# Weighting and summing the gathered expert rows of a two-layer network: on ScalarE and VectorE in place of VectorE and TensorE

### Which function is being tuned?

```python
probs = jax.nn.sigmoid(x @ router_w.T + expert_bias[None, :])
top_w, top_idx = jax.lax.top_k(probs, 8)
top_w = top_w / (jnp.sum(top_w, axis=-1, keepdims=True) + 1e-09) * 2.5
combine = zeros.at[jnp.arange(T)[:, None], top_idx].set(top_w)
h1 = jax.nn.silu(jnp.einsum('th,eih->eti', x, w_gate))
routed = jnp.einsum('eti,ehi->th', h1 * combine.T[:, :, None], w_down)
shared = jax.nn.silu(x @ w_gate_shared.T) @ w_down_shared.T
g = _silu(routed + shared)
x = x + s * g          # s: layer 1's attention
```

### Which lines change?

ScalarE waits for a tile's gathers and scales the eight rows of each token by their weights, in eight activations in place. VectorE sums the eight with one reduction into `acc`; the step `end` on VectorE adds the shared expert's output from PSUM, and ScalarE applies silu to that in SBUF. The products by the identity are gone, and the shared expert's product stands alone in one PSUM bank. The steps `weigh`, `finish` and `end` stand one slot later, and the last batch's `end` and `finish` stand in three parts of their own slots.

```diff
-    plan(base + w0, ("weigh", b, 0))
+    plan(base + w0 + 1, ("weigh", b, 0))
     if b:
-        plan(base + w0, ("finish", b - 1, 0))
+        plan(base + w0 + 1, ("finish", b - 1, 0))
...
-    plan(base + w3, ("weigh", b, 3), ("end", b, 0))
-plan(LAST_SLOT - 1, ("finish", NB - 1, 0))
+    plan(base + w3 + 1, ("weigh", b, 3))
+    if b < NB - 1:
+        plan(base + w3 + 1, ("end", b, 0))
+plan(PERIOD7 + 6, ("end", NB - 1, 0))
+plan(PERIOD7 + 7, ("end", NB - 1, 1), ("finish", NB - 1, 0))
+plan(PERIOD7 + 9, ("end", NB - 1, 2), ("finish", NB - 1, 1), ("finish", NB - 1, 2))
...
 TensorE
-            def d_weigh(b, t):
-                i = b * T + t
-                pe.wait_ge(two["w_ready"], i + 1)
-                for k in range(TOPK1):
-                    last = nc.tensor.matmul(ending(b, t)[:, t * D:(t + 1) * D], ident[:], y8[:, i % RG, k, :], start=False, stop=(k == TOPK1 - 1),
-                                            skip_group_check=True)
-                last.then_inc(two["y8_used"], 1)
...
 ScalarE
+            def d_weigh(b, t):
+                i = b * T + t
+                act.wait_ge(two[f"gath{i % RG}"], 16 * TOPK1 * (i // RG + 1))
+                for k in range(TOPK1):
+                    y = y8[:, i % RG, k, :]
+                    last = nc.scalar.activation(y, y, ACT.Copy, scale=w8all[:, b, t * TOPK1 + k:t * TOPK1 + k + 1])
+                last.then_inc(two["w_ready"], 1)
+
+            def d_end(b, part):
+                t0, t1, k = ends(b, part)
+                act.wait_ge(two["acc_ready"], k)
+                nc.scalar.activation(og[:, t0:t1, :], og[:, t0:t1, :], ACT.Silu).then_inc(two["g_ready"], 1)
...
 VectorE
             def d_weigh(b, t):
                 i = b * T + t
                 y = y8[:, i % RG, :, :]
-                dve.wait_ge(two[f"gath{i % RG}"], 16 * TOPK1 * (i // RG + 1))
-                nc.vector.tensor_tensor(y, y, w8all[:, b, t * TOPK1:(t + 1) * TOPK1].unsqueeze(2).broadcast_to([P, TOPK1, D]), ALU.mult)\
-                    .then_inc(two["w_ready"], 1)
+                dve.wait_ge(two["w_ready"], i + 1)
+                nc.vector.tensor_reduce(acc[:, t, :], y.rearrange("p k d -> p d k"), AX.X, ALU.add).then_inc(two["y8_used"], 1)
+
+            def d_end(b, part):
+                t0, t1, k = ends(b, part)
+                dve.wait_ge(two["y8_used"], b * T + t1)
+                dve.wait_ge(two["sh_ps"], b + 1)
+                if b:
+                    dve.wait_ge(two["out_stored"], 16 * b)
+                nc.vector.tensor_tensor(og[:, t0:t1, :], acc[:, t0:t1, :], A2[:, t0 * D:t1 * D].rearrange("p (t d) -> p t d", d=D), ALU.add)\
+                    .then_inc(two["acc_ready"], 1)
```

More of the change, by code:

```diff
@@ L200, with ends @@
 AFTER = {}
+def ends(b, part):
+    return (0, T, b + 1) if b < NB - 1 else (*ENDS[part], NB + part)
 def plan(slot, *items):
@@ L237 @@
         plan(base + w0, ("mix", c, 0))
-    plan(base + w1, ("weigh", b, 1))
+    plan(base + w1 + 1, ("weigh", b, 1))
     if more:
         plan(base + w1, ("mix", c, 2))
-    plan(base + w2, ("weigh", b, 2))
+    plan(base + w2 + 1, ("weigh", b, 2))
     if more:
@@ L380, in build @@
         XT, HP, HTP, A0, A1, A2 = U, B, ACC, X0, X1, V
-        def ending(b, t):
-            return A2 if b < NB - 1 or t < T // 2 else (A0, A1)[t % 2]
         sems = {n: (ctx.enter_context(nc.semaphore(n)), LINKS.get(n, per)) for n, per in PER_BATCH.items()}
@@ L558, in _ @@
                         load_end(b + 1)
-                if s - 5 in BASE[1:]:
-                    b = BASE.index(s - 5)
+                if s - 6 in BASE[1:]:
+                    b = BASE.index(s - 6)
                     store_out(b - 1, 0, T, b)
@@ L904, in d_shared_up @@
                 if b:
-                    pe.wait_ge(two["g_ready"], b)
+                    pe.wait_ge(two["acc_ready"], b)
                 nc.tensor.matmul(A2[0:INTER, :], wgs[:], xsh[:], start=True, stop=True).then_inc(two["sg_ps"], 1)
@@ L909, in d_shared_down @@
                 pe.wait_ge(two["sg_ready"], b + 1)
-                if b == NB - 1:
-                    pe.wait_ge(two["s1_ready"], NB)
                 for t in range(T):
-                    bank = ending(b, t)
-                    last = nc.tensor.matmul(bank[:, t * P:(t + 1) * P], sg[0:INTER, t * P:(t + 1) * P], wds[:],
-                                            start=(t == 0 or bank is not A2), stop=False, skip_group_check=True)
+                    last = nc.tensor.matmul(A2[:, t * P:(t + 1) * P], sg[0:INTER, t * P:(t + 1) * P], wds[:], start=True, stop=True)
                 last.then_inc(two["sh_ps"], 1)
-            def d_weigh(b, t):
-                i = b * T + t
-                pe.wait_ge(two["w_ready"], i + 1)
-                for k in range(TOPK1):
-                    last = nc.tensor.matmul(ending(b, t)[:, t * D:(t + 1) * D], ident[:], y8[:, i % RG, k, :], start=False, stop=(k == TOPK1 - 1),
-                                            skip_group_check=True)
-                last.then_inc(two["y8_used"], 1)
             steps2 = {n[2:]: f for n, f in locals().items() if n.startswith("d_")}
@@ L1707, in d_weigh, with d_finish @@
                 y = y8[:, i % RG, :, :]
-                dve.wait_ge(two[f"gath{i % RG}"], 16 * TOPK1 * (i // RG + 1))
-                nc.vector.tensor_tensor(y, y, w8all[:, b, t * TOPK1:(t + 1) * TOPK1].unsqueeze(2).broadcast_to([P, TOPK1, D]), ALU.mult)\
-                    .then_inc(two["w_ready"], 1)
-            def finish(b, t0, t1, k):
+                dve.wait_ge(two["w_ready"], i + 1)
[8 more added lines that the diff above has]
+                    .then_inc(two["acc_ready"], 1)
+            def d_finish(b, part):
+                t0, t1, k = ends(b, part)
+                dve.wait_ge(two["s1_ready"], b + 1)
+                dve.wait_ge(two["x1f_loaded"], 16 * (b + 1))
                 dve.wait_ge(two["g_ready"], k)
@@ L1717, in finish @@
                 nc.vector.tensor_tensor(o, o, x1f[:, t0:t1, :], ALU.add).then_inc(two["out_ready"], 1)
[L1719 to L1726, removed]
             steps2 = {n[2:]: f for n, f in locals().items() if n.startswith("d_")}
```

### Where does the old version spend its time?

One profiled execution on the slowest core, in us unless ns is written; L12 is line 12 of the kernel. 1 busy time (PEld: TensorE's weight loads), 2 busy tenths in 40 slices (PEclk: granted clock), 3 DMA queues, 4 the chain that ended last, 5 costly groups with the idle time before them and its releaser, 6 DMA issues. The chain is left out here.

```text
span 1391.0 us, 22616 instructions
## 1 busy us (share of the span) xinstructions
PE 1221.4 (88%) x7200; PEld 722.6 (52%) x7200; DVE 886.0 (64%) x2571; ACT 619.6 (45%) x1293; POOL 558.4 (40%) x574
## 2 busy tenths in 40 slices
PE   4999999998999999999979987898888897898943
PEld 2434443433433434344434365687777686786843
DVE  4546867868868768678677553626383764738551
ACT  1433323234223232333223275886657675586610
POOL 0000450540631622603505314316665655656664
PEclk9999999999999999999999999999899998999966
DMA  9952012012112121120178379757466564655521
GB/s 298 304 218 91 25 37 91 33 41 80 42 35 81 40 65 57 46 84 23 38 214 251 104 223 265 248 179 215 137 189 186 166 205 137 204 167 174 175 73 42
DMA packets 155822, 183.69 MB, mean 132 GB/s; under 512 B 16621, under 2 KB 104237, under 8 KB 155078
## 3 DMA queue, kind: packets, MB, share of 16 engines
q1 hardware_dynamic: 139334, 148.83, 33.6%
q0 software_dynamic: 16384, 33.59, 8.8%
HBM read 83.79 MB, written 98.57 MB: 131 GB/s over the span
## 5 line engine op out<-in xcount | busy, mean ns | idle before, releaser
L1190 POOL DMA_INDIRECT y<-y_rows,idxy x256 | 278.4, 1088 | 214.2 <-DMA y<-y_rows,idxy 98.8
L1154 POOL DMA_INDIRECT rows<-xn,idx x256 | 248.8, 972 | 86.1 <-issue 84.4
L1019 ACT ACTIVATE hs<-GY 128x512 f32<-128x512 f32 x176 | 104.9, 597 | 332.5 <-PE GY L762 332.3
L778 PE MATMUL ACC<-hs,wff 128*128 128x512 f32 x352 | 187.5, 622 | 0.0
L762 PE MATMUL GY<-xn0T,wff 128*128 128x512 f32 x352 | 185.7, 609 | 0.0
L1709 DVE TENSOR_TENSOR y<-y,w8all 128x1024 f32<-128x1024 f32 x32 | 39.2, 1224 | 160.8 <-DMA y<-y_rows,idxy 160.4
L1135 POOL TENSOR_TENSOR ppause<-neg_half 128x1 f32<-128x1 f32 x32 | 6.3, 198 | 279.8 <-DVE idx L1484 230.4
L812 PE MATMUL U<-ident,xg 128*128 128x128 f32 x576 | 93.5, 286 | 21.3 <-ACT xT L1035 17.7
L922 PE MATMUL V<-y,ident 128*128 128x128 f32 x480 | 73.2, 316 | 41.6 <-DVE y L1709 41.6
L1128 POOL TENSOR_TENSOR rs<-rs,neg_half 128x4 f32<-128x4 f32 x16 | 16.4, 1025 | 228.6 <-DVE rs L1228 228.6
L1541 DVE TENSOR_TENSOR hs<-hs,B 128x512 f32<-128x512 f32 x96 | 65.6, 683 | 64.5 <-PE B L768 35.2
(11 more groups left out here) (268 smaller groups left out, 2213.1 us busy)
## 6 DMA issues: line engine op xcount, KB each, us to landing
xg<-rows SPq DMA_DIRECT2D x144, 256.0 KB
y_rows<-ys SPq DMA_DIRECT2D x144, 256.0 KB
rows<-zero SPq DMA_DIRECT2D x2, 12288.0 KB, 47.1
rows<-zero SPq DMA_DIRECT2D x6, 2048.0 KB, 9.5
wd<-in_wd SPq DMA_DIRECT2D x1, 5120.0 KB, 24.9
wff<-in_w SPq DMA_DIRECT2D x3, 1408.0 KB, 8.7
rows<-xn,idx POOLq DMA_INDIRECT x256
y<-y_rows,idxy POOLq DMA_INDIRECT x256
```

Of the source, the lines that this page charges most:

```text
L778: nc.tensor.matmul(ACC[:, :], w2_0[:, v, :], hs[:, v % RH, :], start=(v == 0), stop=(v == U0 - 1))\
L1019: nc.scalar.activation(hs[:, u % RH, :], G[u % 2][:, :], ACT.Silu).then_inc(sem["silu_ready"], 1)
L1154: pool.indirect_dma_start(rows, bass.IndirectOffsetOnAxis(ap=idx[:, t * 8 + k:t * 8 + k + 1], axis=0), xn1[:, t, :], None)\
L1190: pool.indirect_dma_start(y8[:, i % RG, k, :], None, y_d[0:groups * Q * P, :], bass.IndirectOffsetOnAxis(ap=idxy[:, b, t * 8 + k:t * 8 + k ...
```

### How long did it take before?

| | |
|---|---|
| median of 3 runs | 1399.09 us (1389.68 to 1399.21) |
| profiled execution: time, span | 1392.86 us, 1391.0 us |
| TensorE, weight load | 1221.4 us (88%), 722.6 us (52%) |
| VectorE, ScalarE | 886.0 us (64%), 619.6 us (45%) |
| GpSimd | 558.4 us (40%) |
| mean granted TensorE clock | 0.956 |
| indirect gathers of `y8` (L1190) | 256, busy 278.4 us |

### What did the forecast say?

The prediction took GpSimd's gather chain as the bound from 934 us: 16 us gained there, of which TensorE's and ScalarE's chain, taken as even and 8 us ahead, lets about 8 to 10 through: 1388 us, range 1366 to 1413.

### Faster or slower?

Slower: a run takes 2.0% more time than it did.

The changed kernel takes 1423.67 us (median of 10 runs, 1415.42 to 1428.57) against 1394.82 us of the kernel before (10 runs): a ratio of 1.0203, 95% interval 1.0171 to 1.0234. It is slower by about 29 us, where 1388 us had been forecast. The profiled execution took 1431.2 us, with a span of 1429.3 us; it is a little above the ten.

A forecast was written before the change was run, and what follows sets the result against it.

The forecast's parts named there:

- GpSimd's chain of gathers sets the time, with TensorE's chain some 8 us ahead: From 934 us on, GpSimd's 32 tiles of eight indirect reads set the pace; TensorE's chain runs about 8 us ahead.
- The chain of groups loses 0.8 us a tile, gets the waits back, and comes out even: ScalarE and TensorE handing over groups: 21 us lost in 28 tiles, some 20 us of waits regained; 8 us ahead, no more.
- The copies take 3.2 us a tile: ScalarE's 256 scaled copies at 394 ns each: 101 us, 3.2 us a tile, against 2.4 us a tile leaving TensorE.
- The reduction takes 1.2 us: VectorE's reduction replacing the multiply: 1.2 us, counted among what comes into the tail.
- 16 us gained on the gathers, as the reduction doesn't stretch them: GpSimd's gathers: VectorE's multiply stretches them 0.4 to 0.9 us a tile, about 16 us; the replacing reduction should not.
- The tail is even within 1 us: At the kernel's end, 1.2 + 2.4 us leave; 3.2 us of copies and 1.2 us of reduction come.
- The strongest way to the other side: ScalarE, waiting for gathers, holds back TensorE's copies; groups' chain lengthens 21 us less 8 lead: about 1412 us; slower over 1%: 0.21.

### Why was the prediction wrong?

The main cause of the slowdown: the change moved VectorE's last step of a batch (`finish`) behind 10 us of attention work, and the output store that waits for it stands in SyncE's program ahead of the stores and loads of the next groups. SyncE stood up to 8 us a batch in that one wait (47.5 us in six), ScalarE then waited 49.3 us for its output buffer where it had been 10.4, and a batch took 67.9 us where it had taken 58.8. With `finish` alone put back ahead of that work the changed kernel took 1383.9 us in place of 1423.7; with `finish` left late and only the output store moved four slots back in SyncE's order it took 1392.0 us.

It isn't a cost of its own place, though. The kernel before, with `finish` and the output store one slot later, took 1387.2 us, no more than as it was. Part of that is that SyncE's wait was shorter there, 4.4 us at most, as no reduction stands ahead of `finish`. The rest is that the change had also filled the chain in which TensorE and ScalarE hand over the groups: with the wait of 8.0 us left in place, and the copies cut from 2.44 to 1.15 us a tile, the changed kernel took 1390.6 us, 33 us less (one activation a tile in place of eight, which leaves seven of the eight weights out). The copies have their price with the order mended too: 1372.2 against 1383.9 us, or ratios of 0.9812 and 0.9949 to the kernel before beside each. Of the 9.1 us that a batch grew, the mended order gives back 6.7 us (67.9 to 61.2), and `end` one slot later 3.4 us more (61.2 to 57.8). There ScalarE had stopped 2.7 us for VectorE's reduction and sum, and TensorE 3.7 us behind it. With these two steps moved the change takes 1375.2 us, a ratio of 0.9885 (0.9824 to 0.9945) to the kernel before. So moving the work from TensorE to ScalarE is by itself no net loss.

Point by point:

- "GpSimd's chain of gathers sets the time, with TensorE's chain some 8 us ahead": right for the kernel before, where GpSimd began the last batch's gathers 2.43 us after its own last ones. In the changed kernel it waited there 24.08 us for the results of the last groups. The bound had passed to the chain of groups. The 8 us were counted to the end of ScalarE's last copy, though, and a store of `y_rows` takes 3.2 us more to land (the median in the profile of the changed kernel), so the lead was nearer 5 us, an estimate.
- "The chain of groups loses 0.8 us a tile, gets the waits back, and comes out even": this is the step that failed. It set off busy times and never followed the order of the steps, though the kernel and its diff had it: who stands behind `mix`, which store waits for that, what stands behind the store, and where ScalarE waits for VectorE in `end`. It came out 9.1 us a batch longer, and a lead of 8 us in all was gone within one batch. The waits didn't come back either: TensorE lost the 41.6 us for VectorE's multiply, but its waits ahead of the products that turn a group, for the loaded rows `xg` and for ScalarE's copy of the group before, rose from 18.5 to 82.1 us, and ahead of the attention's product with `a1T` from 0.7 to 19.3 us.
- "The copies take 3.2 us a tile": eight times 394 ns. The duration was right for one (401 ns here), but eight in a row take 2.44 us, as they overlap. The Trainium skill, "ScalarE: Activation LUTs", section "What ACT_TABLE_LOAD costs", has it so: back-to-back activations overlap by about 93 ns. By that, eight of 394 ns would come to 394 + 7 x 301 = 2.5 us, an estimate, and the trace, with 2.44 us, is close to it. So the copies cost ScalarE what the products had cost TensorE (2.4 us), and the loss of 0.8 us a tile, 21 us in all, wasn't there.
- "The reduction takes 1.2 us": it took 1.93 us, and it lies in the path of `finish` and of `end`.
- "16 us gained on the gathers, as the reduction doesn't stretch them": right. Issues came down by 20.6 us (278.4 to 257.8), and of 256 gathers 25 took over 1.2 us, where 50 had. All 31 that began during a multiply by the weights took over 1.2 us; of the 31 that began during the reduction in its place one did. The gain was real and didn't count, since that chain no longer set the end.
- "The tail is even within 1 us": right. From the last gather's landing to VectorE's last operation it is 5.8 us, before 6.0 us.
- The strongest way to the other side, ScalarE's work holding back the groups, at 1412 us, had the direction and the chain. It had neither the wait behind the output store nor that in `end`, its 21 us of copies weren't there, and it fell 12 us short. That it came near is luck.

That the mended order came to 1384 us, near the 1388 forecast, is no proof of the sum: there GpSimd still waited 16.67 us for the last groups, so it wasn't the gather chain that set it.

What stays open: TensorE's granted clock fell to 0.76 to 0.83 between 1095 and 1330 us, where it had been 0.86 to 0.94, and products that follow such a wait can take longer (the four that turn a page group into `U` 1.11 us against 0.66 us). From 850 us on, the products that both kernels have kept TensorE busy 416.6 us before and 454.6 us in the changed kernel, so of the 80.7 us of products by the identity that the change took off TensorE (73.2 us, and 7.5 us into the other banks) about 38 us came back as longer ones. How much of the 29 us that is, no run has separated. With `finish` put back alone they took 448.3 us, 6.3 us less, while the span of the profile fell by 37.0 us (1429.3 to 1392.3); so most of what that edit gave back was waits. The two ways to undo the store's wait took 1384 and 1392 us, but on two chips; the ratios to the kernel before, 0.9949 and 0.9971, have intervals that overlap, so there is no difference to explain.

### What carries over to other kernels?

When a diff moves work and also moves steps, follow each moved step by its waits: which engine's program stands behind it, and what stands behind that. A store that waits for one slow step delays every load and store behind it in the program of the engine that issues them. Two chains that run nearly level (here at most 8 us apart) have no room for "about even": find out what each extra microsecond a batch does, times the number of batches.

### What did the runs show of the hardware?

- A reduction of eight values each whose innermost step is 512 bytes takes 1.93 us for 128x1024 fp32 to 128x128, where the same over adjacent elements takes 1.21 us. The Trainium skill, "SBUF — State Buffer", section "Door 1: The DMA port swizzle", says that SBUF has 16-byte lines and that each access that crosses to a new one pays a penalty. The two durations are in keeping with that; no run varied the step alone.
- The issue of a gather on GpSimd, 0.94 us alone, can be held by VectorE's two-input operations. All 31 gathers that began during the multiply by the weights took 1.27 us or more, 1.55 us in the mean. One that began during the multiply of L1628 ended 0.81 us after it (L1628 ends at 1193.72 us, the gather at 1194.53):

```profile
1191.36 2.36 DVE L1628 TENSOR_TENSOR prod<-pos,v 128x1024 f32<-128x1024 f32 x2
...
1192.61 1.92 POOL L1190 DMA_INDIRECT y<-y_rows,idxy  x1 [2.40 <-DMA y<-y_rows,idxy]
```

The Trainium skill, "SBUF — State Buffer", section "Who interferes with whom", says that `tensor_reduce` never contends on this chip, and the changed kernel agrees: of 31 gathers that began during its reductions of `y8`, 30 took at most 0.95 us. The section also has a VectorE operation with two inputs in SBUF contend with a GpSimd instruction that reads SBUF, but infers that `tensor_tensor` leaves the writing of descriptors alone. Here `tensor_tensor` stretches the issue of gathers all the same, and the measurement decides; whether the reading of their indices or the writing of descriptors is held, the rows don't tell.
